# Last 96 gate and up rows of every unit packed into full-width products, with an expert's packed steps moved to its end

## Time and profile before

| what | value |
| --- | --- |
| time, median of 3 runs | 893.25 us (891.38 to 895.49) |
| the profiled execution's span | 895.8 us |
| TensorE matmul busy | 809.3 us (90%) |
| TensorE weight load busy | 696.6 us (78%) |
| VectorE busy | 616.2 us (69%) |
| ScalarE busy | 485.2 us (54%) |
| GpSimd busy | 506.4 us (57%) |
| gate and up matmuls, L1828 | 239.3 us, 1440 instructions |
| down matmuls, L1859 | 124.5 us, 1008 instructions |

### The profile page before, as it was taken

The page is one execution under the profiler, slowest core; times in us unless marked ns, Lnnn a source line. Parts: engine busy times, 40 slices in busy tenths (PEclk is TensorE's granted clock), DMA queues, the critical chain, the costliest instruction groups (busy, mean ns, idle before and its releaser), DMA issues. The chain is left out here.

```text
span 895.8 us, 19608 instructions
## 1 busy us (share of the span) xinstructions
PE 809.3 (90%) x7206; PEld 696.6 (78%) x7206; DVE 616.2 (69%) x1352; ACT 485.2 (54%) x1080; POOL 506.4 (57%) x650
## 2 busy tenths in 40 slices
PE   4265699999999999999898898999999999999998
PEld 3265577777777677777565778999999999999887
DVE  6999356688888989988754686665565565464276
ACT  5555222677676666666554233565665665665432
POOL 1999223425544547764456754367777777773700
PEclk9676798899999999999887699999999999999999
DMA  9333488676866565555302302266777667662582
GB/s 307 106 67 73 105 127 93 108 107 99 148 102 96 84 93 85 86 85 86 51 15 72 110 1 61 85 133 156 126 138 169 122 129 182 120 126 31 59 282 95
DMA packets 107527, 96.72 MB, mean 108 GB/s; under 512 B 30024, under 2 KB 104616, under 8 KB 107432
## 3 DMA queue, kind: packets, MB, share of 16 engines
q1 hardware_dynamic: 90584, 73.66, 39.2%
q0 software_dynamic: 15360, 21.15, 14.8%
q10 hardware_dynamic: 1488, 0.66, 0.4%
HBM read 40.99 MB, written 28.65 MB: 78 GB/s over the span
## 5 line engine op out<-in xcount | busy, mean ns | idle before, releaser
L1828 PE MATMUL bank<-xt,split 128*128 128x320 f32 (+4 forms) x1440 | 239.3, 324 | 3.8 <-DVE xt L1977 1.7
L1828 PEld LDWEIGHTS bank<-xt,split 128*128 128x128 f32 (+1 forms) x1440 | 217.6, 181 | 15.8 <-issue 4.8
L1025 DVE TENSOR_REDUCE mx<-bank 128x2 f32<-128x512 f32 x256 | 164.7, 686 | 44.3 <-PE bank L1210 43.8
L955 ACT ACTIVATE pr<-bank 128x512 f32<-128x512 f32 x256 | 139.7, 598 | 43.1 <-PE bank L1214 42.0
L2059 DVE TENSOR_TENSOR hf<-bank,sg 128x320 f32<-128x320 f32 (+5 forms) x123 | 63.6, 517 | 140.2 <-ACT sg L1951 138.2
L2115 POOL DMA_INDIRECT sum_scratch<-yb,sum_row x75 | 119.4, 1592 | 49.9 <-ACT yb L1930 31.9
L1951 ACT ACTIVATE sg<-bank 128x320 f32<-128x320 f32 (+5 forms) x123 | 56.7, 461 | 125.4 <-PE bank L1828 122.4
L1859 PE MATMUL bank<-split,hid 128*128 128x256 f32 (+1 forms) x1008 | 124.5, 283 | 0.0
L1859 PEld LDWEIGHTS bank<-split,hid 128*128 128x128 f32 (+1 forms) x1008 | 121.2, 189 | 0.5
L2106 POOL DMA_INDIRECT xg<-y_scratch,sum_row x80 | 86.2, 1077 | 54.7 <-issue 19.8
L1210 PE MATMUL bank<-split 48*128 48x256 f32 x512 | 101.2, 312 | 10.4 <-DVE mx L1025 6.0
(11 more groups left out here) (227 smaller groups left out, 1365.0 us busy)
## 6 DMA issues: line engine op xcount, KB each, us to landing
split<-raw SPq DMA_DIRECT2D x189, 128.0 KB, 4.8
raw<-in_L_ffn_w_gate_dram SPq DMA_DIRECT2D x16, 352.0 KB, 3.6
raw<-in_L_ffn_w_up_dram SPq DMA_DIRECT2D x16, 352.0 KB, 4.2
sum_scratch<-zero SPq DMA_DIRECT2D x1, 4736.0 KB, 17.6
y_scratch<-y SPq DMA_DIRECT2D x16, 256.0 KB, 3.0
raw<-in_L_ffn_w_down_dram SPq DMA_DIRECT2D x16, 256.0 KB, 4.8
h_scratch<-h_out SPq DMA_DIRECT2D x30, 128.0 KB, 2.7
out_dram<-h_tok SPq DMA_DIRECT2D x7, 512.0 KB, 4.1
```

The lines of the kernel that those rows point to most:

```text
L955: A_(pr[:, 2 * (i % 4) + k].rearrange("p t s -> p (t s)"), psum[S2B + k], ACT.Exp, scale=SCALE).then_inc(p_ready, 1)
L1025: nc.vector.tensor_reduce(mx[:, :, 2 * j + k], psum[S1B + k].rearrange("p (t s) -> p t s", t=QT), AX.X, ALU.max).then_inc(s1_max, 1)
L1828: last = mm(psum[bank + q % 2][0:FW[f], 0:cw], gu[:, l, dt, g, f * P:f * P + FW[f]], x_view(i, r)[:, dt, c0:c0 + cw], start=(m == 0), stop ...
```

```diff
+        cut = at + 4 * self.DT * (self.F - self.rest + self.tail)
+        gu = (self.split[:, at:cut].rearrange("p (l t n) -> p l t n", l=2, t=self.DT),
+              self.split[:, cut:mid].rearrange("p (t n) -> p t n", t=self.DT))
+        return (gu,
...
-        sp.dma_start(dn[0:self.rest, self.FT - 1], wd[full:]).then_inc(done, 16)
+        cut = self.F - self.tail
+        sp.dma_start(dn[0:self.tail, self.FT - 1], wd[cut:]).then_inc(done, 16)
+        sp.dma_start(dn[self.tail:self.rest, self.FT - 1], wd[full:cut]).then_inc(done, 16)
+
+    GU = 3
 
     def pieces(self, b, gu, dn):
+
 
         rgu, rdn = self.views(b)
         r, f = self.rest, self.FT - 1
-        return [(rgu, gu[:, 0], gu[:, 1]), (rdn[:, 0:f], dn[:, 0, 0:f], dn[:, 1, 0:f]),
+        whole, last = self.F - self.rest, self.F - self.tail
+        (main, narrow), n = gu, 2 * (self.rest - self.tail)
+        return [
+            (rgu[:, :, :, 0:whole],) + tuple(main[:, l, :, 0:2 * whole].rearrange("p t (g f) -> p t g f", g=2)
+                                             for l in range(2)),
+            (rgu[:, :, :, last:],) + tuple(main[:, l, :, 2 * whole:].rearrange("p t (g f) -> p t g f", g=2)
+                                           for l in range(2)),
+            (rgu[:, :, :, whole:last],) + tuple(narrow[:, :, n * l:n * (l + 1)].rearrange("p t (g f) -> p t g f", g=2)
+                                                for l in range(2)), (rdn[:, 0:f], dn[:, 0, 0:f], dn[:, 1, 0:f]),
...
-    K = [FT * len(c) for c in COLS]
+    STEPS = [[(c, f) for c in cols for f in range(FT - 1)] + [(c, FT - 1) for c in cols] for cols in COLS]
+    K = [len(steps) for steps in STEPS]
...
+    H, FULL = weights.tail, F - weights.rest
+    SUMS = [len(cols) for cols in COLS]
...
-                    c0, cw = COLS[i][j // FT]
-                    f = j % FT
+                    (c0, cw), f = STEPS[i][j]
                     q = GU[i] + j
                     need(pe, hf_ready, q - 1)
-                    for g, bank in ((0, GB), (1, UB)):
-                        m = 0
+                    main, narrow = gu
+                    gate, up = psum[GB + q % 2], psum[UB + q % 2]
+                    parts = [(dt, l, r) for dt in range(DT) for l, r in PARTS]
+                    x = [x_view(i, r)[:, :, c0:c0 + cw] for r in range(2)]
+                    if f < FT - 1:
+                        for g, bank in ((0, gate), (1, up)):
+                            for m, (dt, l, r) in enumerate(parts):
+                                at = FULL * g + f * P
+                                last = mm(bank[:, 0:cw], main[:, l, dt, at:at + P], x[r][:, dt], start=(m == 0),
+                                          stop=(m == len(parts) - 1))
+                    else:
+                        for m, (dt, l, r) in enumerate(parts):
+                            mm(gate[:, 0:cw], main[:, l, dt, 2 * FULL:], x[r][:, dt], start=(m == 0),
+                               stop=(m == len(parts) - 1))
+                        mm(up[:, 0:cw], narrow[:, 0], x[0][:, 0], start=True, stop=False)
                         for dt in range(DT):
-                            for l, r in PARTS:
-                                last = mm(psum[bank + q % 2][0:FW[f], 0:cw], gu[:, l, dt, g, f * P:f * P + FW[f]],
-                                          x_view(i, r)[:, dt, c0:c0 + cw], start=(m == 0), stop=(m == 3 * DT - 1))
-                                m += 1
+                            mm(up[0:H, 0:cw], narrow[:, dt, 0:H], x[1][:, dt], start=False, stop=False)
+                        for dt in range(1, DT):
+                            last = mm(up[:, 0:cw], narrow[:, dt], x[0][:, dt], start=False, stop=(dt == DT - 1))
                     last.then_inc(gu_ps, 1)
...
-                whole, high, _ = weights.pieces((n + 1) % 2, *weights.expert(n))[0]
-                A_(high, whole, ACT.Copy).then_inc(gw_hi, 1)
+                for whole, high, _ in weights.pieces((n + 1) % 2, *weights.expert(n))[:weights.GU]:
+                    last = A_(high, whole, ACT.Copy)
+                last.then_inc(gw_hi, 1)
...
                         act.wait_ge(gu_ps, q + 1)
                         need(act, hf_ready, q - 1)
-                        A_(sg[0:FW[f], q % 2, 0:cw], psum[GB + q % 2][0:FW[f], 0:cw], ACT.Silu).then_inc(sg_ready, 1)
+                        rows = P if f < FT - 1 else H
+                        if f == FT - 1:
+                            A_(sg[H:, q % 2, 0:cw], psum[UB + q % 2][H:, 0:cw], ACT.Copy).then_inc(tail_low, 1)
+                        last = A_(sg[0:rows, q % 2, 0:cw], psum[GB + q % 2][0:rows, 0:cw], ACT.Silu)
+                        if f == FT - 1:
+                            act.wait_ge(tail_sums, TS[i + 1] - K[i] + j + 1)
+                            narrow = sg[H:FW[f], q % 2, 0:cw]
+                            last = A_(narrow, narrow, ACT.Silu)
+                        last.then_inc(sg_ready, 1)
                         if j:
                             hid_high(i, j - 1)
...
-                whole, high, low = weights.pieces((n + 1) % 2, *weights.expert(n))[0]
-                TT(low, whole, high.bitcast(F32), ALU.subtract).then_inc(gw_lo, 1)
+                for whole, high, low in weights.pieces((n + 1) % 2, *weights.expert(n))[:weights.GU]:
+                    last = TT(low, whole, high.bitcast(F32), ALU.subtract)
+                last.then_inc(gw_lo, 1)
...
+                        if f == FT - 1:
+                            dve.wait_ge(tail_low, TS[i + 1] - K[i] + j + 1)
+                            TT(sg[H:, q % 2, 0:cw], psum[UB + q % 2][0:H, 0:cw], sg[H:, q % 2, 0:cw],
+                               ALU.add).then_inc(tail_sums, 1)
                         dve.wait_ge(sg_ready, q + 1)
                         need(dve, hl_ready, q - 1)
-                        TT(hf[0:FW[f], q % 2, 0:cw], psum[UB + q % 2][0:FW[f], 0:cw], sg[0:FW[f], q % 2, 0:cw],
-                           ALU.mult).then_inc(hf_ready, 1)
+                        if f < FT - 1:
+                            TT(hf[:, q % 2, 0:cw], psum[UB + q % 2][:, 0:cw], sg[:, q % 2, 0:cw],
+                               ALU.mult).then_inc(hf_ready, 1)
+                        else:
+                            TT(hf[0:H, q % 2, 0:cw], psum[GB + q % 2][H:, 0:cw], sg[0:H, q % 2, 0:cw], ALU.mult)
+                            TT(hf[H:FW[f], q % 2, 0:cw], sg[FW[f]:, q % 2, 0:cw], sg[H:FW[f], q % 2, 0:cw],
+                               ALU.mult).then_inc(hf_ready, 1)
```

More of the change, by code:

```diff
@@ L966, in _ @@
                             router.copy_places(sums_bank())
-                    for k in {(C - 1, 7): (0,), (C, 1): (1, 2)}.get((c, i), ()):
-                        act.wait_ge(sw_loaded, 64)
+                    for k in {(C - 1, 7): (0, 1, 2), (C, 1): (3, 4)}.get((c, i), ()):
+                        act.wait_ge(sw_loaded, 80)
                         whole, high, low = shared_w.pieces(0, *shared_w.shared())[k]
@@ L1156, in _ @@
                     if (c, i) == (C, 0):
-                        shared_low(0)
+                        for k in range(shared_w.GU):
+                            shared_low(k)
                     if (c, i) == (C + 1, 1):
-                        shared_low(1)
+                        shared_low(3)
                     if (c, i) == (C + 1, 4):
@@ L1165, in _ @@
                         dve.wait_ge(router.list_ps, router.LISTED)
-                        shared_low(2)
+                        shared_low(4)
         @block.tensor
@@ L1645, in __init__ @@
         self.rest = F - (self.FT - 1) * P
+        self.tail = P // 2
         self.gu_cols = self.DT * 2 * F
@@ L1657, in region @@
         at, mid = 2 * self.cols * k, 2 * self.cols * k + 2 * self.gu_cols
-        return (self.split[:, at:mid].rearrange("p (l t g f) -> p l t g f", l=2, t=self.DT, g=2),
+        cut = at + 4 * self.DT * (self.F - self.rest + self.tail)
+        gu = (self.split[:, at:cut].rearrange("p (l t n) -> p l t n", l=2, t=self.DT),
+              self.split[:, cut:mid].rearrange("p (t n) -> p t n", t=self.DT))
+        return (gu,
                 self.split[:, mid:at + 2 * self.cols].rearrange("p (l t d) -> p l t d", l=2, t=self.FT))
@@ L1731, in experts @@
     COLS = [[(0, CAP // 2), (CAP // 2, CAP // 2)] if is_expert(i) else [(0, NT[i] * P)] for i in range(NU)]
-    K = [FT * len(c) for c in COLS]
+    STEPS = [[(c, f) for c in cols for f in range(FT - 1)] + [(c, FT - 1) for c in cols] for cols in COLS]
+    K = [len(steps) for steps in STEPS]
     R = [(t + 1) // 2 for t in NT]
     NX = [XB if is_expert(i) else int(i > 0) for i in range(NU)]
+    H, FULL = weights.tail, F - weights.rest
+    SUMS = [len(cols) for cols in COLS]
     def before(counts):
         return [sum(counts[:i]) for i in range(NU + 1)]
-    GU, DN, XN = before(K), before(R), before(NX)
+    TS, GU, DN, XN = before(SUMS), before(K), before(R), before(NX)
     XP = before([XB if is_expert(i) else 0 for i in range(NU)])
@@ L1763, in experts @@
```

(15 more changed lines are left out.)

## The result

The changed kernel takes 920.32 us (median of 4 runs, 917.88 to 924.21), the kernel before 893.68 us beside it: a ratio of 1.0304, with a 95% interval of 1.027 to 1.0338. TensorE does what was meant: 7124 matmuls for 7206, and 799.3 us busy for 809.3 us. It now stops in the down product of 15 units. The profiled executions span 895.8 us before and 916.0 us after; that is 20.2 us, while the medians differ by 26.6 us. The stage with the 25 units starts 3.6 us earlier in the second one, and from there on the changed kernel takes 23.8 us more. The early start is spread between executions: in the seven traces of this case the stage starts anywhere between 498.62 and 504.65 us, in no order that follows the changes.

The account below looks back on a forecast made before the run. TensorE was taken to bound the kernel, back to back in inner experts at 16.99 us each. 893.25 us less 13.4 of products, plus 13.5 of waits and 1 before the first expert, gave 894.4 us, range 885.5 to 903.

Parts of the forecast that it names:

- 13.4 us of products saved: TensorE, two products fewer per column block: 0.60 us per expert, 9.6 us in 16, plus 3.3 and 0.5 us in shared units.
- 1 us before them: Before the first expert: the wait for xt on VectorE may grow by about 1 us.
- the wait per expert: Down product's third part waits for its bank behind two packed steps: 0.9 to 1.0 us in 14 experts, about 13.5 us.
- the last shared units: As in other shared units, the packed step's chain hides behind 8.52 us of products, so no added wait.

## Why the prediction was wrong

The prediction was no change: 894.4 us, from 13.4 us of products saved, 13.5 us of waits in the experts and 1 us before them. The kernel took 920.32 us for 893.68 us, outside the range that ended at 903. The step that failed is the wait per expert: the mechanism was named rightly, but the term of 13.5 us was about 23 us. Three other places, priced at nothing or at 1 us, cost some 13 us: the shared units before the experts, the first two experts and the last shared units.

**The main cause.** A packed step replaces one SiLU and one multiply by a copy, an add, two SiLUs and two multiplies, alternating between ScalarE and VectorE, each 0.43 to 0.49 us and most of them waiting for the one before. Two such chains stand in each expert, and the release of the down bank and the last part of the next expert's input were queued behind them on ScalarE. TensorE stopped in the down product of 15 units, for 1.36 us in an inner expert, 19.5 us in all. With the packed products kept and the old two instructions behind them (which leaves out the addition of the low part and part of the SiLU and multiplication), the kernel took 883.6 us, so the packed elementwise work costs 36.7 us. With all of that work kept, but the release of the bank and the next input moved ahead of the end of the second chain, the kernel took 896.0 us. So 24.3 of the 36.7 us, two thirds, lie in what stood behind the chain in the queues, and not in how much work it is. The other 12 us stayed. The profiled executions of these last two kernels differ by 7.3 us in the experts and by 3.6 us each in the shared units before and behind them; no run here tried to win those back.

**Right: what the products are worth.** I took 0.60 us per expert from products of 0.150 us. With the old two instructions behind the packed products an expert took 16.39 us for 16.99 us. Over the whole kernel that run gained 10.3 us where the sum had 13.4 us; its interval, a ratio of 0.982 to 0.9925, is 7 to 16 us, and in the profiled executions the stage of the 25 units was 12.6 us shorter.

**Right: the order is free.** I put no price on the new order of steps. With the order alone changed and nothing packed, the kernel took 893.8 us for 893.95 us.

**Right mechanism, too small: the wait per expert.** I forecast 0.9 to 1.0 us in 14 experts, 13.5 us. An expert got slower by 1.03 us although it saved 0.60 us, so the stop costs about 1.63 us. Of that, 1.36 us are shown as idle. The other 0.27 us are in the down product itself: its 36 and 9 products took 4.51 and 1.33 us, for 5.57 us in one stretch of 45. Fourteen such stops are about 23 us for my 13.5 us. One part of the gap is the chain: from the start of the unit, I had the bank released after 16.4 us, and it was after 16.8 us (667.22 less 650.43). I spaced two VectorE instructions in a row by their usual 0.41 us (657.30 and 657.71). In the packed steps they stand 0.51 to 0.52 us apart (662.17, 662.68, 663.20, 663.72); four such pairs lie on the way to the release, by my estimate 0.4 us together. The Trainium skill, VectorE: DVE Perf Modes, section Two Vector instructions with no wait between them, has the rule: "A held instruction starts only when every earlier Vector instruction has finished", and one is held when an input or the output starts in another group of 32 partitions than the last read or write of the same memory did. The packed steps read and write from partitions 0, 64 and 96 in turn, the plain ones from 0, so the trace agrees with it. The other part is the 0.27 us that a stop costs beside the idle time, which I had at zero.

**Missed: the shared units before the experts.** I had them free, but for a wait for xt ahead of the first expert that might grow by 1 us. That wait did not grow: it was 1.14 us in both kernels. But from the first product of the 25 units to that of the first expert the kernel took 57.36 us for 55.22 us, where the products alone would have saved 1.7 us, an estimate from my own terms. TensorE had two new stops: 1.61 us for hf ahead of the second unit's packed step, and 1.31 us in the third unit for `split`, part of the routing, which is also in VectorE's queue there. With the old two instructions behind the packed products the stretch took 54.47 us. So the packed elementwise work cost about 3 to 4 us here. Which place in VectorE's queue it is was not tried.

**Missed: only a short down product stands between the first two experts.** The loss that I had ahead of the first expert came one unit later. The down product between the first and second experts is that of a shared unit of two tiles, 18 products in 2.35 us, where the others have 45 in 5.58 us. The same chain, with xt behind it, then stopped TensorE for 3.68 us. After that stop the granted clock fell in the windows view, which is that of the changed kernel:

```profile
570.00:575.00 5.00, 3.34 (x27) 3.10 (x26) 3.82 (x9) 3.20 (x8) 0.00 (x0) 1.00 0.76 240
575.00:580.00 5.00, 2.98 (x11) 3.01 (x12) 2.28 (x5) 0.74 (x2) 0.00 (x0) 0.66 0.01 3
```

A mean of 0.66 is a mix of the two levels, 1.2 and 2.4 GHz, and the 48 products behind the stop took 8.61 us for 7.20 us. In the kernel in which only the bank was drained earlier (909.7 us), a stop of 3.7 us stood ahead of a clock of 0.62 and then 0.70. In the one in which the next input was moved ahead too (896.0 us), the stop was 1.1 us, the clock stayed at 1.00 and the products took 7.29 us. First and second experts together lost 5.4 us.

**Missed: the last shared units.** I said that 8.52 us of products hide the chain there. From the last expert's end on, the kernel took 69.1 us for 66.4 us, where the products alone would have saved 2 us. VectorE also adds the experts' sums to the output there, and an add that waits for its DMA stood ahead of the packed step:

```profile
873.70 0.69 DVE L2056 TENSOR_TENSOR h_tok<-h_tok,raw 128x512 f32<-128x512 f32 x1 [3.16 <-DMA raw<-sum_scratch]
874.43 0.68 DVE L2099 TENSOR_TENSOR sg<-bank,sg 64x512 f32<-64x512 f32 x1
```

```profile
877.25 3.04 PE L1854 MATMUL bank<-xt,split 128*128 128x512 f32 x12 [0.75 <-DVE hf L2108]
881.69 1.65 PE L1858 MATMUL bank<-xt,split 128*128 128x512 f32 x6 [1.40 <-DVE hf L2104]
...
904.82 0.97 PE L1858 MATMUL bank<-xt,split 128*128 128x256 f32 x6 [1.42 <-DVE hf L2104]
```

TensorE waited 0.75, 1.40 and 1.42 us for hf. With the old two instructions behind the packed products the same stretch took 65.5 us. So the packed elementwise work cost 3.6 us here too. How much of it is the add's place ahead of the packed step was not tried.

**What fell in my own account of the result.** After the trace I held the two adjacent packed steps to be the cause. With the old order put back and everything still packed, the kernel took 920.0 us: the wait for the bank went, and one of 1.08 us for hf came, since the third step's chain then stood behind the split of the next weights. Not adjacency, but the chain's length against the slack at each place, is what counts.

## What to carry to other kernels

Price an elementwise change by the latency from TensorE's result to what TensorE next waits for, through both engines' queues, and not by the engines' busy share: here both were busy for two thirds of an expert, and the change still lost 3%. Then look at every place where the hiding stretch is shorter than in the steady state (the first and last units, and those around the first expert), and at everything queued behind the chain that doesn't depend on it; moving four such instructions per expert ahead was worth 24 us. A saving of 0.6 us of products against eight more elementwise instructions per expert needs that slack first. No kernel here with all the packed work came out below the kernel before.

## What I had not expected of the hardware

- ScalarE shows the same spacing as VectorE. Two plain activations in a row start 0.33 us apart (657.68 and 658.01 in the changed kernel); the packed step's copy from partition 64 on and the SiLU from partition 0 on start 0.46 us apart (660.01 and 660.47), which is the whole of the first one. The Trainium skill, ScalarE: Activation LUTs, section What ACT_TABLE_LOAD costs, says that ACTIVATEs back to back overlap by about 93 ns. The plain pair agrees (the first is 0.44 us long, the second starts 0.33 us behind it); the packed pair doesn't overlap.
- A stop of TensorE between the parts of a down product costs more than the idle time shown: 1.36 us idle went with about 1.63 us lost per expert.
- A stop of 3.68 us was followed by a lower granted clock (0.66 from 575 to 580 us); the stops of 1.36 us, 18 us apart, were not (1.00 throughout).
